# A graph network on one core: dividing the row loads and block stores of the far passes anew over SP, ACT and GpSimd

**Trace summary.** The page is one execution under the profiler, slowest core; times in us unless marked ns, Lnnn a source line. Parts: engine busy times, 40 slices in busy tenths (PEclk is TensorE's granted clock), DMA queues, the critical chain, the costliest instruction groups (busy, mean ns, idle before and its releaser), DMA issues. The chain is left out here.

```text
span 2929.3 us, 60409 instructions
## 1 busy us (share of the span) xinstructions
PE 2452.8 (84%) x13912; PEld 1830.2 (62%) x13912; DVE 1625.4 (55%) x6197; ACT 1120.3 (38%) x2563; POOL 1686.0 (58%) x1779
## 2 busy tenths in 40 slices
PE   1288888888658888887999999999765999999996
PEld 1166666678548788874555555555454777777774
DVE  6566666644756666661222222222264688888886
ACT  0277777740004455551222222222100455555554
POOL 0477777730323742227777777777433466666666
PEclk6588988885559999998999999999855999999998
DMA  9377777753559999995555555555355666666664
GB/s 370 110 209 206 207 210 211 205 155 108 171 151 296 339 333 318 316 302 145 150 158 151 157 150 157 152 156 152 108 173 152 188 200 199 202 203 198 200 198 132
DMA packets 675828, 578.29 MB, mean 197 GB/s; under 512 B 69279, under 2 KB 540745, under 8 KB 675716
## 3 DMA queue, kind: packets, MB, share of 16 engines
q1 hardware_dynamic: 530916, 341.46, 40.8%
q0 software_dynamic: 51648, 115.25, 14.0%
q10 hardware_dynamic: 93152, 120.16, 11.5%
HBM read 372.57 MB, written 204.03 MB: 197 GB/s over the span
## 5 line engine op out<-in xcount | busy, mean ns | idle before, releaser
L1572 POOL DMA_INDIRECT got<-part,idx_h x596 | 582.8, 978 | 181.5 <-issue 181.5
L817 POOL DMA_INDIRECT xx<-in_x,idx_t x392 | 377.0, 962 | 139.8 <-issue 118.3
L1651 DVE TENSOR_TENSOR mb<-psM,b2B 128x512 f32<-128x512 f32 x98 | 67.8, 691 | 540.4 <-PE psM L1609 540.4
L1400 POOL DMA_INDIRECT dst<-part,idx_h x188 | 178.2, 948 | 274.9 <-ACT ho L1435 164.2
L845 ACT ACTIVATE hh<-xx,nmr,rstd 128x128 f32<-128x128 f32 x784 | 311.0, 479 | 0.0
L1631 ACT ACTIVATE G<-psH,b1c 128x512 f32<-128x512 f32 x196 | 124.0, 683 | 432.0 <-PE psH L1603 432.0
L1806 ACT ACTIVATE z<-v,nmr,rstd 128x128 f32<-128x128 f32 x392 | 161.5, 482 | 281.8 <-DVE nmr L1833 281.8
L1248 PE MATMUL psAf<-ohf,rowsf 128*128 128x128 f32 x704 | 168.5, 416 | 102.8 <-DMA rowsf<-m_rows 46.3
L878 DVE BATCH_NORM_STATS2 stat<-xx 128x6 f32<-128x128 f32 x784 | 160.5, 277 | 164.0 <-issue 124.6
L1740 POOL TENSOR_TENSOR y<-z,gammaB 128x512 f32<-128x512 f32 x98 | 124.7, 1273 | 213.1 <-DVE o L1844 142.0
L1609 PEld LDWEIGHTS psM<-W2s,G 128*128 128x128 f32 x1568 | 182.3, 192 | 73.5 <-issue 73.5
(11 more groups left out here) (275 smaller groups left out, 5329.1 us busy)
## 6 DMA issues: line engine op xcount, KB each, us to landing
pt<-part SPq DMA_DIRECT2D x196, 256.0 KB
part<-ztile ACTq DMA_DIRECT2D x7, 3584.0 KB, 26.4
xx<-in_x SPq DMA_DIRECT2D x98, 256.0 KB
db<-local_rows SPq DMA_DIRECT2D x98, 256.0 KB
h_rows<-hh SPq DMA_DIRECT2D x98, 256.0 KB, 2.9
rows<-h_rows SPq DMA_DIRECT2D x392, 64.0 KB
x<-in_x SPq DMA_DIRECT2D x98, 256.0 KB
x1b<-xo ACTq DMA_DIRECT2D x98, 256.0 KB
```

The source lines that it names most:

```text
L817: nc.gpsimd.indirect_dma_start(out=xx[g % 8][:, 4 + j, :], out_offset=None, in_=x[:, :], in_offset=bass.IndirectOffsetOnAxis(ap=idx_t[:, g ...
L1400: nc.gpsimd.indirect_dma_start(out=tile[:, :], out_offset=None, in_=h1[:, :], in_offset=bass.IndirectOffsetOnAxis(ap=idx_h[:, g, j, 1:2], ...
L1572: nc.gpsimd.indirect_dma_start(out=got[g % 3][:, c, j, :], out_offset=None, in_=h1[:, :], in_offset=bass.IndirectOffsetOnAxis(ap=idx_h[:, ...
```

**Old kernel.**

| | us |
|---|---|
| median of 3 runs | 2933.44 (2932.5 to 2941.38) |
| profiled execution, its own time | 2930.81 |
| its span | 2929.3 |
| row loads of the first far pass, first to last issue on SP | 724.2 to 850.6 |
| row loads of the second far pass, the same | 2112.1 to 2237.6 |
| busy in the span: TensorE matmul, VectorE, GpSimd | 2452.8, 1625.4, 1686.0 |

**Reference program.**

```python
def _L0_gnn_ref(x, W, a, edge_index):
    h = x @ W
    e = leaky_relu((h @ a1)[src] + (h @ a2)[dst], negative_slope=0.2)
    msgs = softmax(e)[:, None] * h[src]
    return segment_sum(msgs, dst, num_segments=N_NODES)
def _L1_gnn_ref(node_features, edge_features, ...):
    msg_in = concatenate([node_features[src], node_features[dst], edge_features], axis=-1)
    m = gelu(msg_in @ W1 + b1) @ W2 + b2
    agg = segment_sum(m, dst) / maximum(cnt, 1.0)[:, None]
    upd = gelu(concatenate([node_features, agg]) @ U1 + b3) @ U2 + b4
    return _layernorm(upd + node_features) * gamma + beta
x = x + _L0_gnn_ref(relu(_layernorm(x)), ...)
x = x + _L1_gnn_ref(relu(_layernorm(x)), edge_attr_64, ...)
```

**Modification.** SP issues three of the four row loads of a group and no store. ACT issues the fourth load, and one store, of group g-4 in place of g-5. GpSimd issues three stores, with a distance of two in its own order in place of five (it has nothing else in its order). The thresholds of the waits for stores follow the new counts.

```diff
-                def store_sums(eng, kind, stored, i, q, ks):
-                    g5, q5, _ = before(i, q, 5, 4)
+                def store_sums(eng, kind, stored, i, q, ks, lag):
+                    g5, q5, _ = before(i, q, lag, 4)
...
                             if live(0):
-                                load_rows(sp, mybir.EngineType.SP, i, q, (0, 1))
-                            if live(5):
-                                store_sums(sp, mybir.EngineType.SP, f_st, i, q, (0,))
+                                load_rows(sp, mybir.EngineType.SP, i, q, (0, 1, 2))
...
                             if live(0):
-                                load_rows(act, mybir.EngineType.Activation, i, q, (2, 3))
-                            if live(5):
-                                store_sums(act, mybir.EngineType.Activation, f_st, i, q, (1,))
+                                load_rows(act, mybir.EngineType.Activation, i, q, (3,))
+                            if live(4):
+                                store_sums(act, mybir.EngineType.Activation, f_st, i, q, (0,), 4)
...
-                            if live(5):
-                                store_sums(pool, mybir.EngineType.Pool, f_sw, i, q, (2, 3))
+                            if live(2):
+                                store_sums(pool, mybir.EngineType.Pool, f_sw, i, q, (1, 2, 3), 2)
...
-                            held(pool, f_st[q], 32 * n)
-                            held(pool, f_sw[q], 32 * n)
+                            held(pool, f_st[q], 16 * n)
+                            held(pool, f_sw[q], 48 * n)
...
-                                past(dve, f_st[q2], 32 * (turn2 - 1))
-                                past(dve, f_sw[q2], 32 * (turn2 - 1))
+                                past(dve, f_st[q2], 16 * (turn2 - 1))
+                                past(dve, f_sw[q2], 48 * (turn2 - 1))
```

**Estimate beforehand.** The prediction took each far pass to be bound by its slowest queue, GpSimd after the change: 3.15 against 2.94 us a group, 18 us for both passes, less small credits, +16 us: 2949 us, between 2922 and 2966.

**Effect.** The edit cost 0.67% of the run time.

The changed kernel takes 2953.35 us (2950.31 to 2958.16, 6 runs) beside 2932.97 us before (2930.44 to 2941.38, 6 runs): 20.4 us more, a ratio of 1.0067 with a 95% interval of 1.0051 to 1.0082. The profiled execution took 2953.03 us, its span is 2951.4 us, 22.1 us longer than before.

The account below looks back on a forecast made before the run.

Parts of the forecast that it names:

- That SP and ACT paced the kernel before, and the change relieves them: Far passes: SP and ACT table reads, loads and stores fill the 2.94 us group step; the change shortens both.
- the 2.7 us that had been estimated for it: SP's queue in the far passes: near 2.7 us a group after the change, with one table read and one more issue.
- The step of 3.15 us: GpSimd's queue in the far passes: three stores and a typical table read take nearer 3.15 us a group, against 2.94 us.
- 3.33 us: GpSimd's step from the old drain: 2.38 us, plus 0.75 us for a third store and about 0.2 us for a third entry.
- The sum: Both far passes: (3.15 - 2.94) x 43 = 9 us a pass, 18 us for both, less small credits: +16 us.
- The first groups and the drain of the queues as a small credit: Far passes: a little off the 18 us, for the other queues' shorter drain and first groups paced by loads and sums.
- The strongest way to the other side: GpSimd's table read overlaps its last store's issue, its step falls under 2.7 us, 20 us gained: 2913 us; chance of faster 0.17.

**Why the prediction was right, and where its terms were off.**

The forecast was 2949 us, slower, and 2953.35 us was measured, +20.4 us where +16 us was forecast. Two of its terms were off and partly made up for each other.

**The main cause.** The two far passes are where the time was lost, and GpSimd's queue became their slowest part. A group of its stores took 2.95 us with two stores, in step with the others, and 3.28 us with three, because the queue then hardly ever waits. Its step is three issues 0.75 us apart and a table read of 0.863 us before them. For most of the first pass it started on a group some 8 us after the group's first sum for it was written, where in the kernel before it started 0.7 us after. With the third store moved from SP to GpSimd, and the row loads and the distances left as they were, the kernel was 1.0058 times the one before (1.0037 to 1.0078), 20.2 us slower. With three row loads left on SP, but GpSimd back at two stores and ACT at two, it was 1.0012 times (1.0001 to 1.0024). With all of the change, and GpSimd's table read alone cut from 0.863 to 0.322 us, it was 0.9925 times (0.99 to 0.995), faster than before.

**That SP and ACT paced the kernel before, and the change relieves them: held.** Before, GpSimd waited for its sums, and the next sum in a buffer began only 1.6 to 2.5 us after SP's late store from it ended. With the change TensorE's wait for rows in the first pass fell from 40.6 to 14.7 us, and once GpSimd's read was short, SP's row loads of the first pass ran from 719.9 to 835.7 us, 2.69 us a group, so SP's three loads allow the 2.7 us that had been estimated for it. The relief was real, but behind GpSimd it gained nothing. The Trainium skill ("DMA: Bandwidth & Descriptors", section "Issuing engines are not separate DMA queues") says that issuing from several engines saves only sequencer time, usually small beside the transfer. In this kernel such time set the pace all the same: between 740 and 845 us the transfer engines were busy 57% of the time in the changed kernel, and 0.54 us less a group in GpSimd's queue was worth 1.4% of the whole kernel.

**The step of 3.15 us: undersized.** For a group of three stores on GpSimd the forecast took 3.15 us. In it the third table entry was put at 0.2 us, worked out from the shortest reads of one and two entries, and added to the typical read of two, 0.54 us. The typical read of three took 0.863 us, 0.32 us more, and the step was 3.28 us. The drain of the kernel before, where a step of two stores took 2.38 us with nothing to wait for, led to 3.33 us; that figure, set aside as too slow, was the nearer one. Over 86 steps the difference of 0.13 us is 11 us. Some 5 of these are not the pace of the step: where the loop ends, one store was held up by 2.6 us more than the others, once a pass, in each of the three kernels with three stores on GpSimd; no store within a group was held up so in those with two. The sum had no term for it, and its cause is open; without it the step is 3.22 us.

**The first groups and the drain of the queues as a small credit: missed in size.** The sum took off about 2 us, for a shorter drain of the other queues and for the first groups. What came was another thing: GpSimd's own last queue drain ahead of the barrier fell from 7.25 to 2.27 us in each pass, 10 us in all, which nothing in the prediction was about. With that the account, taking the steps of the first pass for both, is +28.8 us of steps (0.335 x 86), +1.5 us for the third stores of the last groups and -10 us of drain: +20 us. Without those 10 us it would have been +30 us, so that the total came out within 5 us of the forecast is partly luck.

**The strongest way to the other side, that GpSimd's read would hide behind its last issue: did not come.** If GpSimd had read the table while it issued the last store, its step would have fallen under SP's. Most of its gaps between groups were 1.1 to 1.4 us in the loop, and 1.1 to 1.3 us in the drain, and the read lay in them whole: the median gap of the first pass was 1.22 us with the read of 0.863 us and 0.66 us with the read of 0.322 us, so some 0.35 us beside the read in both. The faster outcome existed, but by a shorter read, not by overlap: four entries instead of three gave 2904.87 us where the kernel before took 2926.49 us.

**What to carry to other kernels.**

When issues are moved from one queue to another, add up each queue's whole step, register reads included, and look for a place in the trace where the receiving queue runs with nothing to wait for: its step there, plus one issue and what the longer register read adds, is the new pace if it is above the old one. An engine that idles half of a step by its busy time can still be a full queue: GpSimd's three stores show as 1.6 us of a step of 3.28 us. Whether it is full, the distance from a sum to its own store tells, counted off group by group: 0.7 us where it waited, 8 us where it was full. The releaser that the profile names beside the store did not tell it. And time the small reads by their number of entries before choosing how to divide them, as they need not grow in step.

**What the runs showed of the hardware that was not expected.**

A read of the table into registers on GpSimd took 0.540 us for two entries, 0.863 us for three and 0.322 us for four (medians). One entry took 0.284 us on SP. That the read of four starts at the group's first entry is hardly what makes it quick, though no run on GpSimd tried the start alone: SP's reads of three in the changed kernel, which take start rows from the table, began there too and took at least 0.665 us (view of that line, first pass):

```profile
L1153 SPq TENSOR_LOAD <-ctl x43: 665/677/945, 725.4 to 843.2; - x43
```

Why four are quick was not tried further.

The drain of GpSimd's queue at the end of a pass took 7.25 us with two stores a group (88 a pass) and 2.27 us with three (132 a pass), to within 0.01 us in three kernels each and both passes, whatever the distance. The passes here with fewer stores on GpSimd so paid 5 us more at their end, and the cause is open. No other number of stores was tried.

GpSimd's record of a store was 0.54 us, beside some 0.33 to 0.36 us of an issue on SP or ACT. The Trainium skill ("Perfetto Trace Analysis", section "DMA Instruction — SWDGE (GPSIMD)") says that such a record ends when the descriptors are written, not when the data has moved. The trace agrees: in the changed kernel VectorE's next sum in a buffer, which waits until the stores from it have landed, never began less than 1.5 us after the record of GpSimd's last store from it had ended, and VectorE waited 35.6 us for landings in the first pass.
